# Planes loaded from x1 on chip, and filtered planes written straight into x1 on chip

**Profiler page.** How to read it: one execution, slowest core, us unless ns; L and a number is a source line. 1 busy time by engine, 2 the same in 40 slices (tenths; PEclk the granted TensorE clock), 3 DMA queues, 4 the chain that set the end, 5 groups by cost and what they waited for, 6 DMA issues and landing times.

```text
span 3985.3 us, 151540 instructions
## 1 busy us (share of the span) xinstructions
PE 3349.7 (84%) x60162; PEld 2482.7 (62%) x60162; DVE 2878.3 (72%) x4489; ACT 2162.6 (54%) x2834; POOL 879.0 (22%) x484
## 2 busy tenths in 40 slices
PE   1898969889797988979889798897979889798995
PEld 1575757656675766657656576566756756566670
DVE  5667959688595976858678586785958678595863
ACT  1335646465564655646555464655646556465655
POOL 0222313122131322313122121221313223131310
PEclk9998989989898998989989899898989989899995
DMA  9958889887887978889887798878879788896767
GB/s 220 222 131 247 232 214 261 218 245 220 223 248 209 260 212 236 230 212 254 214 241 220 200 256 217 237 222 223 249 209 259 206 242 229 210 260 186 207 175 200
DMA packets 422873, 892.69 MB, mean 224 GB/s; under 512 B 89412, under 2 KB 213444, under 8 KB 422084
## 3 DMA queue, kind: packets, MB, share of 16 engines
q1 hardware_dynamic: 256644, 532.41, 50.5%
q10 hardware_dynamic: 165440, 349.67, 30.8%
HBM read 569.77 MB, written 311.95 MB: 221 GB/s over the span
## 4 chain that ended last, share of the span: by engine, by line
PE 44%; DMA 18%; SPq 18%; issue 9%; DVE 7%; ACT 2%; ACTq 2%; DVEq 0%; POOL 0%; POOLq 0%
PE ps L601 31%; PE ps L629 6%; DMA x<-s_x_split 5%; SPq L253 4%; DMA gt<-in_x 4%; DMA planes<-s_x_split 4%; SPq L244 3%; PE ps L702 3%; PE ps L704 3%; DMA s_dw_out<-work 3%; SPq L238 3%; SPq L229 2%; DMA x<-s_dw_out 2%; SPq L224 2%; SPq L218 2%
## 5 line engine op out<-in xcount | busy, mean ns | idle before, releaser
L601 PE MATMUL ps<-zh,wt 64*64 64x448 f16 (+1 forms) x34560 | 1847.1, 341 | 59.5 <-DVE x L868 40.5
L601 PEld LDWEIGHTS ps<-zh,wt 64*64 64x64 f16 x34560 | 1223.1, 108 | 582.8 <-issue 277.7
L397 POOL TENSOR_TENSOR zl<-z,zh 128x896 f16<-128x896 f32 x448 | 861.9, 1924 | 2793.0 <-ACT z L431 2778.7
L601 PE MATMUL ps<-zl,wt 64*64 64x448 f16 (+1 forms) x17280 | 1082.5, 339 | 8.7 <-issue 8.7
L601 PEld LDWEIGHTS ps<-zl,wt 64*64 64x64 f16 x17280 | 645.4, 108 | 182.0 <-issue 14.1
L428 ACT ACTIVATE zh<-xt,v 128x896 f16<-128x896 f32 x448 | 509.3, 1137 | 453.7 <-PE ps L601 185.7
L629 PE MATMUL ps<-x,w1n 64*64 64x448 f32 x3584 | 487.4, 610 | 287.1 <-DMA x<-s_dw_out 186.4
L868 DVE SCALAR_TENSOR_TENSOR x<-ps,v,xt 64x448 f32<-64x448 f32 x896 | 611.5, 683 | 13.3
L857 DVE SCALAR_TENSOR_TENSOR gt<-gt,v,x 128x896 f32<-128x896 f32 x224 | 329.0, 1469 | 295.3 <-DMA x<-s_x_split 293.8
L876 DVE BATCH_NORM_STATS2 st<-x 128x6 f32<-128x448 f32 x896 | 516.5, 618 | 15.5
L431 ACT ACTIVATE z<-xt,v 128x896 f32<-128x896 f32 x448 | 501.6, 1120 | 0.0
(11 more groups left out here) (96 smaller groups left out, 2054.8 us busy)
## 6 DMA issues: line engine op xcount, KB each, us to landing
xt<-in_x SPq DMA_DIRECT2D x454, 224.0 KB, 4.4
xt<-in_x ACTq DMA_DIRECT2D x442, 224.0 KB, 4.2
xs<-in_x SPq DMA_DIRECT2D x244, 224.0 KB, 4.8
planes<-s_x_split SPq DMA_DIRECT2D x256, 196.0 KB, 4.7
s_dw_out<-work ACTq DMA_DIRECT2D x256, 196.0 KB, 3.8
x<-s_dw_out SPq DMA_DIRECT2D x896, 56.0 KB, 3.2
x<-s_x_split SPq DMA_DIRECT2D x896, 56.0 KB, 3.8
out_y<-gt ACTq DMA_DIRECT2D x224, 224.0 KB, 4.7
```

The source lines that it names most:

```text
L397: nc.gpsimd.tensor_tensor(zl[:, ring(c), 1:W + 1], z32[:, c % 2], zh[:, ring(c), 1:W + 1], ALU.subtract).then_inc(zl_done, 1)
L601: ins = nc.tensor.matmul(ps[tile_of(h, g), conv_bank(c) + g, e * W:(e + nr) * W], wt[halves[h], hl, 3 * ky + kx, :], zz[halves[h], row:row ...
```

**Old kernel.**

| | before |
|---|---|
| time, median of 3 (lowest, highest) | 3975.24 us (3966.1, 3985.83) |
| the profiled execution: its own time, its span | 3987.11 us, 3985.3 us |
| PE busy | 3349.7 us, 84% |
| PE weight loads, overlapping PE | 2482.7 us, 62% |
| DVE busy | 2878.3 us, 72% |
| ACT busy | 2162.6 us, 54% |
| POOL busy | 879.0 us, 22% |
| granted TensorE clock, mean | 0.924 |
| DMA: moved, mean rate | 892.69 MB, 224 GB/s |
| DMA: HBM read, written | 569.77 MB, 311.95 MB |

**Task.**

```python
def _dwconv(x, w, b, pad): ...            # depthwise, one filter per channel
def _L1_conv_ref(x, w_1xk, b_1xk, w_kx1, b_kx1, w1, b1):
    x1, x2 = (x[:, :SPLIT], x[:, SPLIT:])                      # SPLIT = 16
    x1 = _dwconv(x1, w_1xk, b_1xk, [(0, 0), (PAD, PAD)])       # 31 taps along a row
    x1 = _dwconv(x1, w_kx1, b_kx1, [(PAD, PAD), (0, 0)])       # 31 taps down a column
    out = jnp.concatenate((x1, x2), axis=1)
    out = jnp.einsum('bchw,oc->bohw', out, w1[:, :, 0, 0]) + b1[None, :, None, None]
    return jax.nn.gelu(out, approximate=False)

# layer 0: group norm over pairs of channels, masked 3x3 convolution, residual
x = x + _L0_conv_ref(_gn(x), ...)
# layer 1: group norm, filters on the first 16 channels, 1x1 mix, gelu, residual
x = x + _L1_conv_ref(_gn(x), ...)
```

**Modification.** The plane loads read x1 itself, one DMA for each half plane, with one partition as the source and 112 as the destination. The first four of them are issued at the end of the phase before, ahead of the last two saves. The filtered planes are written from dt_ into x1, one DMA for each half; the first waits until the saves have landed. The DRAM tensor d_dram, the loads from it and their semaphores are gone; the first mixing matmul waits for all stored planes instead. Two loads of statistics (SB, SB + 1) move from the end of the stage on the SP queue into the phase. GpSimd's program uses the turned form of the loop over images.

```diff
-    d_dram = nc.dram_tensor("s_dw_out", (SPLIT, H, W), F32, kind="Internal").ap()
...
-            def load_d(j):
-                for h in range(2):
-                    r = HH * h + BL * j
-                    sp.dma_start(x1[C * h:C * h + SPLIT, BL * j:BL * j + BL, :], d_dram[:, r:r + BL, :]
-                                 ).then_inc(d_in[j % DR], 16)
...
+            def load_plane(m, c):
+                for h in range(2):
+                    sp.dma_start(zt[:, c % 4, h], x1[C * h + c:C * h + c + 1, :, :]).then_inc(zt_in[c % 4], 16)
...
                 if mix:
                     for j in range(2):
                         restore(n, j)
-                        load_d(j + 3)
+                        if stats:
+                            load_stats(sp, m + 1, ahead + j, (0,))
                 for j in range(CH):
                     if mix and j + 2 < CH:
                         restore(n, j + 2)
+                    if conv and j == CH - 1:
+                        if stats:
+                            sp.wait_ge(stat_used, (m + 2) * CH + 3)
+                        sp.wait_ge(evac_done, (m + 1) * CH + EV0)
+                        for c in range(4):
+                            load_plane(m, c)
+                        save(m, j - 1, 1)
+                        save(m, j, 1)
                     if mix:
                         store(sp, n, j, 0)
-                        if j + 5 < CH:
-                            load_d(j + 5)
...
-                    if conv and j == CH - 1:
-                        save(m, j - 1, 1)
-                        save(m, j, 1)
-                    elif conv and j and j % 2 == 0:
+                    if conv and j and j % 2 == 0:
                         save(m, j - 2, 2)
...
-                sp.wait_ge(saved, (n + 1) * 16 * (CH + 2))
-
-                if conv:
-                    sp.wait_ge(stat_used, (n + 2) * CH + 3)
-
-                def load_plane(c):
-                    sp.dma_start(zt[:, c % 4], s_dram[c:c + 1].rearrange("a (m p) w -> p (a m) w", m=2)
-                                 ).then_inc(zt_in[c % 4], 16)
-
-                for c in range(4):
-                    load_plane(c)
                 for c in range(SPLIT - 4):
                     sp.wait_ge(va_done, n * SPLIT + c + 1)
-                    load_plane(c + 4)
+                    load_plane(n, c + 4)
...
-                if stats:
-                    for k in range(SB, SB + 2):
-                        load_stats(sp, n + 2, k, (0,))
-                for u in range(4):
-                    sp.wait_ge(d_out[u], 1 + (n + 1) * 16 * QS)
-                for j in range(3):
-                    load_d(j)
+                sp.wait_ge(saved, (n + 1) * 16 * (CH + 2))
...
-            images(pool, phase, between)
+            images_turned(pool, phase, between)
...
                 def store_plane(c):
                     act.wait_ge(dw_done, n * SPLIT + c + 3)
-                    act.dma_start(d_dram[c:c + 1].rearrange("a (m p) w -> p (a m) w", m=2), dt_[:, c % 4]
-                                  ).then_inc(d_out[c % 4], 16)
+                    if c == 0:
+                        act.wait_ge(saved, (n + 1) * 16 * (CH + 2))
+                    for h in range(2):
+                        act.dma_start(x1[C * h + c:C * h + c + 1, :, :], dt_[:, c % 4, h]).then_inc(d_out[c % 4], 16)
...
             def mix_chunk(n, j):
-                at = turn(mixes, NI * CH + 1)
-                pe.wait_ge(d_in[j % DR], 32 * (CH // DR * n + j // DR + 1))
-                if last(n):
-                    pe.wait_ge(gelu_done, n * CH + j + (0 if j >= 2 else 1))
+                at = None if isinstance(n, int) else turn(mixes, NI * CH + 1)
+                if j == 0:
+                    for u in range(4):
+                        pe.wait_ge(d_out[u], 1 + 32 * QS * (n + 1))
+                if at is None:
+                    pe.wait_ge(gelu_done, n * CH + j + (0 if last(n) and j >= 2 else 1))
                 else:
                     wait_turn(gelu_done, at, mixes)
```

More of the change, by code:

```diff
@@ L43, in conv_preact_kernel @@
     PAIRS = SPLIT // 2
-    DR = 7
-    assert 2 * C == P and H == W and CH % 4 == 0 and CH % XS == 0 and CH % DR == 0 and SB % 4 == 0 and SA0 % 4 == 0
+    assert 2 * C == P and H == W and CH % 4 == 0 and CH % XS == 0 and SB % 4 == 0 and SA0 % 4 == 0
     assert SUMS + PAIRS + 2 < CH - 1 and CH - SB <= 18 and CH - SA0 <= 20
@@ L141, in conv_preact_kernel @@
         d_out = [sem(f"d_out{k}") for k in range(4)]
-        d_in = [sem(f"d_in{k}") for k in range(DR)]
         r_in = [sem(f"r_in{k}") for k in range(4)]
@@ L500, in plane_norm @@
                 def plane_norm(c):
-                    act.wait_ge(zt_in[c % 4], 16 * (QS * n + c // 4 + 1))
+                    act.wait_ge(zt_in[c % 4], 32 * (QS * n + c // 4 + 1))
                     nc.scalar.activation(zt[:, c % 4], zt[:, c % 4], ACT.Identity, bias=bc[0:HH, c + SPLIT:c + SPLIT + 1],
@@ L944, in plane_out @@
                     dve.wait_ge(vb_done, n * SPLIT + c + 5)
-                    dve.wait_ge(d_out[c % 4], 1 + 16 * (QS * n + c // 4))
+                    dve.wait_ge(d_out[c % 4], 1 + 32 * (QS * n + c // 4))
                     bias = dbias[:, c, :].rearrange("p (m a) -> p m a", a=1)
```

**Estimate beforehand.** It took plane loads from single partitions, 4 us each, to bound the stage before mixing: mixing 13.1 us later, 16 times, plus 210 us, gave 4185 us; range 3790 to 4750, since one partition's rate is unknown.

**Effect.** The edit cost 26.0% of the run time.

The changed kernel takes 5006.96 us (median of 4 runs, 4993.54 to 5020.85), the kernel before on the same chip 3971.8 us: a ratio of 1.2595, 95% interval 1.2558 to 1.2632. It is 26% slower, though it moves 51.5 MB less (841.16 instead of 892.69).

What follows compares the result with a forecast made beforehand.

Steps and rivals of the forecast that it cites:

- The main cause: Plane loads and stores: each half plane (98 KB) is read from one partition of x1 and written into one; slower had chance 0.59.
- The pace of a plane: Plane loads from x1 between convolution and mixing: 4 us per plane, an estimate near the fast bound, against 2.0 us today.
- the rate of one partition: Reading x1: unknown; 4.1 GB/s from the taps' copy makes 24 us per half plane, ten times that rate 2.4 us.
- the sum: Stage before mixing: sixteen planes in from 1221 to 1285, then 12.3 us; mixing 13.1 us later, 16 times, plus 210 us.
- 77 forecast: Stage up to the first mixing matmul: mixing expected to start near 1297.3 instead of 1284.2, 13.1 us later.
- their old 12.3 us: End of the stage: the last plane's filters and store take 12.3 us, as in the kernel before (1266.8 to 1279.1).
- The gain at the two ends: Front and end of the stage between convolution and mixing: 13.3 us saved, 16 times, 213 us.
- the end: Last filtered plane's way back into x1 before mixing: 4.6 us of reloading (1279.59 to 1284.17) goes away.
- those 8.7 us: Front of the stage, ACT's wait for the first plane: loads can leave at about 1221, saving up to 8.7 us.
- The mixing stage is held by PE, so I count nothing: Mixing: the reload's 51 MB no longer pass the DMA engines, but PE holds this stage, so no gain counted.

**Why the prediction was right in its direction and far off in its size.**

The prediction said 4185 us, up to 4750; measured were 5007.

**The main cause was named, and is shown.** Each half plane (98 KB) is read from one partition of x1 and written into one, and a single partition gives and takes data slowly. A variant of the changed kernel that differs only in this, with the same transfers, sizes and 896-byte pieces spread over 112 partitions (the spread variant), took 3870.6 us instead of 5007: 1136 us hang on the single partition. It is mainly bytes that count, not pieces: with half of every row, in as many pieces, the kernel took 4127 us.

**The pace of a plane was right only before the first store: 4 us forecast, 3.65 us measured.** That is from two steps early in one stage (3.57 us in the mean of all 16): 100.4 kB in 3.65 us, 27.5 GB/s for each of the two partitions. The Trainium skill, "SBUF — State Buffer", section "Door 1: The DMA port swizzle", states about 27 GB/s for a port of the memory. The trace agrees. So the rate of one partition, for whose sake the range was made wide, was not what put the time outside it. But the sum took this pace for all sixteen planes. In one stage of the changed kernel the fifteen steps between them took 80.3 us, 5.35 each. Some 10 us went by while ACT stood behind DVE's statistics, whose loads stood behind the planes on the SP queue; afterwards a plane took 5.2 us, with loads of statistics and stores on the same engines. Of the 56 us that this stage was longer than forecast (133.4 us from the statistics' aggregate to the first mixing, 77 forecast), this made 23. Most of it comes without the stores: with only the loads on chip the fifteen steps took 73.9 us in the mean of the stages, against 79.9 with both.

**The step that failed most is the stores.** The sum gave the last plane's filters and its store their old 12.3 us, read where the stores went to DRAM, as if stores into a single partition cost nothing more and needed no time beside the loads. They took 4.6 us a plane, landing in 14.5 us at the median, where the stores to DRAM took 3.8; a backlog of them had to run dry, and from the last plane's normalisation to the mixing 45.3 us passed. That is the other 33 us. With the loads alone on chip this stretch was 16.2 us, and the kernel took 4553 us; with the stores on chip too, 5007. The stores alone on chip made it 4721.

**What both share are the DMA engines, and the sum let loads and stores pass them side by side at no cost.** Once stores ran, the engines were taken up in full at 78 to 89 GB/s, where they had moved 246 GB/s. An 896 B piece took 0.18 us instead of 0.04, and the 3584 B pieces of the statistics' loads 0.7 us near the end of the stage, against 0.25 in the spread variant. With only the loads on chip the engines were not full (share 0.77, 93 GB/s), but DVE waited 516 us in all for stores to DRAM that the change does not touch, against 63 us in the kernel before. How an engine divides its time between the slow pieces and the others was not tested.

**The gain at the two ends was too large.** 213 us were counted as taken away, 13.3 us for each image. With the single partition out of the way, in the spread variant, the stage fell only from 62.2 to 59.4 us, 44 us in all. In one stage of it the first plane was normalised 8.8 us earlier after the aggregate, as counted, but the first bias add came only 3.1 us earlier: DVE's program does the next image's statistics first, and waited 8.8 us for their loads, which stood behind the planes. From first to last bias add it then took 36.0 us instead of 31.0, and the end gave 3.1 us instead of 4.6. And in three of the 16 stages, the first and the last two, the kernel before had little of those 8.7 us to lose: its first plane was normalised 8.2, 9.4 and 7.8 us after the aggregate, where in the others it was 15.5 to 16.8.

**"The mixing stage is held by PE, so I count nothing" was wrong by 85 us.** Without the chunks of filtered rows to reload, the phase fell from 174.8 to 170.4 us (15 times) and the last mixing from 92.4 to 73.3. Why was not tested by itself. The spread variant has the same gain (171.3 and 71.1), and where only the reload and the stores went through DRAM again it was gone (174.6 and 94.9).

**The clock is a consequence.** Its mean fell from 0.924 to 0.81 since PE, waiting in the longer stages, was granted half speed (1.2 GHz) there; stretches of about 110 us inside the phases ran at 1.00, before and after. In the spread variant the mean was back at 0.933.

**What to carry to other kernels.**

A transfer's cost depends on how many partitions it touches at each end, also on chip: the way through DRAM never moved a whole plane through one partition in one go (its saves and reloads touch 16 partitions of a half at a time), and its extra bytes were cheaper. Count such transfers in both directions, with what else the same engines and queues carry, and ask which in-order program sits between an earlier load and its use. A DMA share near 1 with a low rate beside it is the mark of this; take the same transfers with their ends spread, and the difference is the price of the layout.

**What the runs showed of the hardware.**

- One partition gave about 28 GB/s before any plane was stored (100.4 kB in 3.57 us in the mean of 16 stages, 27.5 GB/s in one of them), and took about 22 GB/s when mostly stores ran (100.4 kB in 4.6 us).
- The two halves of a plane, on partitions c and 64 + c, pass mostly side by side: with one of them spread, 74% of the excess stayed. Planes following each other do so little: with those under way on partitions 0, 4, 8 and 12 they came every 2.9 us instead of 3.6 before the first store, and the kernel took 4871 us instead of 5007. How many transfers an engine works on at once, and in which order, is left open.
- Issuing is held up as well: in one stage the first eight plane loads, issued back to back, kept the SP queue from 1184.1 to 1197.0 us, 1.6 us each, where a load of the kernel before took 0.3 and one of the spread variant 0.7 (eight in 5.7). In such a stage the loads of statistics into xs issued by ACT landed in 14.5 us at the median instead of 5.5.
- A page's DMA share can go over 1 (1.08 and 1.10): an 896 B packet then took 0.18 us instead of 0.04, so the share counts packets held up, not data moved.
